# Row sums in the dense stage of a two-layer graph and expert kernel: from whole passes to 25 instructions with a sum each

### What is the reference?

```python
def _sqnorm(x):
    return jnp.sum(x * x, axis=-1, keepdims=True)
def mobius_add(x, y, c):
    x2, y2 = (_sqnorm(x), _sqnorm(y))
    xy = jnp.sum(x * y, axis=-1, keepdims=True)
    num = (1.0 + 2.0 * c * xy + c * y2) * x + (1.0 - c * x2) * y
    den = 1.0 + 2.0 * c * xy + c * c * x2 * y2
    return num / jnp.maximum(den, MIN_NORM)
...
u = expmap(agg, x, c)
h = mobius_matvec(weight, u, c)
b_ball = expmap0(jnp.broadcast_to(bias, h.shape), c)
h = mobius_add(h, b_ball, c)
h_tan = jax.nn.relu(logmap0(h, c))
h = expmap0(h_tan, c)
return project(h, c)
```

### Which lines change?

ScalarE squares each of the 25 blocks in an instruction of its own and lets it sum the row (`accum_out`) straight into the array of node numbers. Other products of rows are 25 instructions on VectorE, each multiplying one block and summing it; their products go to an unused stretch of `work`. VectorE's `total` passes and two multiplication passes drop out, and the clipped values' squares move from ScalarE to VectorE.

```diff
+        junk_d = work[0:BN, dense:dense + NB * D].rearrange("p (b f) -> p b f", f=D)
...
+            def squares(v, to):
+                for b in range(NB):
+                    last = act.activation(tmp3[:, b, :], v[:, b, :], ACT.Square, accum_out=to[:, b:b + 1])
+                return last
...
-            serve(lambda: act.activation(tmp3, X, ACT.Square))
+            serve(lambda: squares(X, sc[1]))
             serve(lambda: act.activation(sc[5][:, :], sc[5][:, :], ACT.Tanh))
-            serve(lambda: act.activation(tmp3, X, ACT.Square))
+            serve(lambda: squares(X, sc[10]))
             with act.Fori(0, NC) as i:
                 xT_copies(i, 0)
-            serve(lambda: act.activation(tmp3, X, ACT.Square))
+            serve(lambda: squares(X, sc[0]))
...
-            serve(lambda: act.activation(tmp3, X, ACT.Square))
-            serve(lambda: act.activation(X, X0, ACT.Square))
+            serve(lambda: squares(X, sc[0]))
...
-            ask(dve.memset(marks[:, 15:16], 0.0), lambda_and_q)
-            total(a2, tmp3)
-            do(tt(tmp3, X0, X, ALU.mult))
-            total(xa, tmp3)
+            def dots(v, w, to):
+                for b in range(NB):
+                    last = dve.tensor_tensor_reduce(out=junk_d[:, b, :], in0=v[:, b, :], in1=w(b), scale=1.0, scalar=0.0,
+                                                    op0=ALU.mult, op1=ALU.add, accum_out=to[:, b:b + 1])
+                do(last)
+
+            def beside_squares():
+                lambda_and_q()
+                dots(X0, lambda b: X[:, b, :], xa)
+
+            ask(dve.memset(marks[:, 15:16], 0.0), beside_squares)
...
-            total(u2, tmp3)
 
             def with_bias():
-                do(of_row(ball, X0, X))
-                total(mb, X0)
+                dots(X, lambda b: ball[0:BN, :], mb)
                 norm_of(xn, u2, t5)
 
             ask(dve.memset(marks[:, 15:16], 0.0), with_bias)
-            total(m2, tmp3)
...
-            ask(dve.memset(marks[:, 15:16], 0.0), lambda: do(ts(X0, X, 0.0, None, ALU.max)))
-            ask(dve.memset(marks[:, 15:16], 0.0), lambda: total(m2, tmp3))
-            total(mb, X)
+            def clipped():
+                do(ts(X0, X, 0.0, None, ALU.max))
+                dots(X0, lambda b: X0[:, b, :], mb)
+
+            ask(dve.memset(marks[:, 15:16], 0.0), clipped)
```

### Where does the old version spend its time?

The page is one execution under the profiler, slowest core; times in us unless marked ns, Lnnn a source line. Parts: engine busy times, 40 slices in busy tenths (PEclk is TensorE's granted clock), DMA queues, the critical chain, the costliest instruction groups (busy, mean ns, idle before and its releaser), DMA issues.

```text
span 2610.6 us, 41936 instructions
## 1 busy us (share of the span) xinstructions
PE 1709.0 (65%) x9654; PEld 1224.8 (47%) x9655; DVE 1728.5 (66%) x6181; ACT 1097.1 (42%) x3445; POOL 1612.1 (62%) x1586
## 2 busy tenths in 40 slices
PE   2567777777867405029986608888888888785291
PEld 2245555555645204025654405656666566564160
DVE  7777776777766785972223428878878778788251
ACT  3344444454443011211211007868777677672020
POOL 0466566566655888887777766656656565530525
PEclk7778788778777757557786758999989989997595
DMA  4233333333378610000000133333333335852353
GB/s 115 79 88 92 86 94 92 84 93 89 88 83 77 119 22 3 2 2 3 2 3 3 8 95 95 99 82 93 98 81 93 82 87 82 84 55 66 99 161 115
DMA packets 164176, 188.90 MB, mean 72 GB/s; under 512 B 89142, under 2 KB 130592, under 8 KB 163961
## 3 DMA queue, kind: packets, MB, share of 16 engines
q0 software_dynamic: 66816, 141.22, 28.0%
q1 hardware_dynamic: 83702, 31.43, 4.9%
q10 hardware_dynamic: 13444, 13.93, 1.7%
HBM read 156.49 MB, written 28.88 MB: 71 GB/s over the span
## 4 chain that ended last, share of the span: by engine, by line
PE 24%; DVE 18%; issue 16%; POOL 3%; DMA 3%; DVEq 3%; ACT 2%; SPq 0%; POOLq 0%; ACTq 0%
PE bank L733 5%; DVE work L1700 4%; PE bank L936 4%; PE bank L899 3%; DVE acc_all L1710 2%; PE bank L969 1%; PE bank L1030 1%; PE bank L1022 1%; POOL tmp_all L659 1%; POOL x_by_expert L640 1%; DMA work<-edges_by_src 1%; ACT rows L1194 1%; PE bank L825 1%; PE bank L970 1%; PE bank L967 1%
## 5 line engine op out<-in xcount | busy, mean ns | idle before, releaser
L591 POOL DMA_INDIRECT work<-table_gnn,small x496 | 484.4, 977 | 369.3 <-issue 176.5
L574 POOL DMA_INDIRECT edges_by_src<-stage_pay,stage_pos x400 | 543.3, 1358 | 121.9 <-issue 115.2
L1700 DVE TENSOR_REDUCE work<-bank 125x4 f32<-125x512 f32 x496 | 305.5, 685 | 81.0 <-PE bank L838 80.9
L753 PE MATMUL bank<-acc_all,work 125*128 x992 | 209.3, 310 | 180.3 <-DVE small L1548 179.3
L763 PE MATMUL bank<-work 128*125 128x257 f32 x992 | 295.1, 457 | 37.7 <-DVE work L1628 37.0
L763 PEld LDWEIGHTS bank<-work 128*125 128x125 f32 x992 | 222.0, 232 | 87.7 <-DVE work L1628 43.0
L1548 DVE CUSTOM_DVE_ANT_0 bank<-work,bank 128x256 f32<-128x256 f32 x496 | 200.0, 446 | 88.6 <-ACT small L1095 57.1
L615 POOL DMA_INDIRECT rows<-table_gnn,work x176 | 174.9, 994 | 130.1 <-PE bank L733 64.3
L1095 ACT ACTIVATE work<-bank 125x1024 bf16<-125x1024 bf16 (+4 forms) x179 | 103.3, 587 | 323.7 <-PE bank L883 149.9
L834 PE MATMUL bank<-work,ident_n 125*125 125x512 bf16 x496 | 205.5, 414 | 36.9 <-DVE work L1700 36.9
L753 PEld LDWEIGHTS bank<-acc_all,work 125*128 125x128 bf16 x992 | 90.6, 101 | 262.3 <-DVE small L1548 195.6
(11 more groups left out here) (493 smaller groups left out, 3831.6 us busy)
## 6 DMA issues: line engine op xcount, KB each, us to landing
work<-table_gnn,small POOLq DMA_INDIRECT x496
x_by_expert<-work ACTq DMA_DIRECT2D x1, 7168.0 KB, 23.9
tmp_all<-x_by_expert SPq DMA_DIRECT2D x14, 512.0 KB, 5.1
y_by_expert<-work SPq DMA_DIRECT2D x14, 512.0 KB, 3.2
edges_by_src<-stage_pay,stage_pos POOLq DMA_INDIRECT x400, 2.6
table_gnn<-rows ACTq DMA_DIRECT2D x1, 3295.9 KB
table_gnn<-rows ACTq DMA_DIRECT2D x1, 3137.2 KB
x_rows<-in_x_dram SPq DMA_DIRECT2D x1, 3125.0 KB
```

The costliest lines, as they stand in the source:

```text
L574: pool.indirect_dma_start(out=buckets[which], out_offset=bass.IndirectOffsetOnAxis(ap=stage_pos[par][:, c:c + 1], axis=0), in_=stage_pay[p ...
L591: pool.indirect_dma_start(out=far0[slot % 2][:, j, 0:S0], out_offset=None, in_=table0, in_offset=bass.IndirectOffsetOnAxis(ap=ebuf0[slot % ...
L753: mm = pe.matmul(bank[1 + j % 5][:, 0:S0], hot_n0[slot % 2][:, j * 128:(j + 1) * 128], parts0[q][:, bass.ds(blocks[j // SUB] * SP, S0)], s ...
L1700: dve.tensor_reduce(tile_max[slot % 2][:, j, :], bank[(slot * T + j) % 3][0:BN, :].rearrange("p (h e) -> p h e", h=H), AX.X, ALU.max).then ...
```

### How long did it take before?

| | |
|---|---|
| median of 3 runs | 2604.1 us (2598.0 to 2604.8) |
| the profiled execution: time, span | 2612.4 us, 2610.6 us |
| VectorE busy in the span | 1728.5 us (66%) |
| ScalarE busy | 1097.1 us (42%) |
| GpSimd busy | 1612.1 us (62%) |
| TensorE busy | 1709.0 us (65%) |
| dense stage that the change touches | 922 to 1113 us of the span |
| first GpSimd scatter issue, first gather of the second graph layer | 861 us, 1537 us |

### Did it help?

Run time went down by 0.58%.

The changed kernel took 2589.6 us (median of 7 runs, 2580.3 to 2594.8) against 2604.1 us (7 runs, 2598.0 to 2609.2), a ratio of 0.9942 with a 95% interval of 0.9925 to 0.9959. Measured again with the experiments, it came to 0.9942 (0.9920 to 0.9963). It is about 15 us faster. The profiled execution of the changed kernel took 2589.7 us (span 2587.9 us).

The account below looks back on a forecast made before the run. The prediction took the end of GpSimd's edge scatter as the bound: two removed product passes give back about 12.5 us, three runs of 25 two-operand instructions add 19.5 us, so 7 us later, 2611 us, range 2590 to 2622.

Parts of the forecast that it names:

- picture of what decides: At the second graph layer's start, the end of GpSimd's edge scatter counts, not the VectorE and ScalarE chain.
- The step that failed: Beside the scatter, three runs of 25 two-operand instructions hold GpSimd as blends do, 5.7 of 10 us, adding 19.5 us.
- the removed passes: Beside the scatter, two product passes go away, and with them about 12.5 us of GpSimd hold-up.
- strongest way to the other side: Accumulator reads leave GpSimd gaps, the runs hold nothing, only the product passes' 12.5 us go away: 2591.5 us.
- faster: Whole kernel faster by over 0.3%: chance 0.29.
- one-operand passes hold nothing: On VectorE beside the scatter, one-operand passes did not hold a GpSimd issue; no size given.
- The dense chain: Serial VectorE and ScalarE work of the dense stage: some 29 us less, but not thought to decide the second layer's start.
- The term mis-sized: On VectorE, a multiply-and-sum of one block takes 0.46 us plus part of its accumulator read, about 11.5 us for 25.
- A gate that was passed over: Before the second layer's first gather, the node table's write was issued 29 us before the scatter ended, so the scatter counts.

Follow-up runs that it names:

- products alone: The kernel before with its two product passes made by 25 multiply-and-sums each, squares and row sums kept as whole passes: ratio 1.0034 (1.0004 to 1.0065).

### Why was the prediction wrong?

The prediction was 2611 us, a little slower; the kernel takes 2589.6 us. Its picture of what decides held. One term, and with it the sign, was wrong.

**What decides.** While VectorE works through the dense stage, GpSimd issues the edge scatter, and the first gather of the second graph layer waits for that scatter. The main cause of the gain is that the change takes two whole product passes (125x6400 elements, two operands) away from VectorE, each of which held one of GpSimd's scatter issues. The number that shows it: with two such passes put back into the changed kernel, nothing else taken away, the scatter went from 654.8 to 668.9 us, the first gather came 14.1 us later and the time went from 0.9942 to 1.0002 of the kernel before. With only the chain of the kernel before made shorter (two row sums left out, scatter unchanged at 665.1 us) the time stayed at 0.9998. With only the multiply-and-sums of the change, it was 0.9939. The prediction had argued this from the kernel before: a first gather that waits for the loads of the scattered edges, and a table write issued 29 us before the scatter's end.

**The step that failed.** The prediction said that three runs of 25 two-operand multiply-and-sums would hold GpSimd as a run of 25 two-operand blends does, 5.7 of every 10 us, and add 19.5 us. They hold nearly nothing. Beside the three runs of the changed kernel 11 of 18 issues took 1.29 to 1.44 us in place of 1.18, in all about 2.5 us. In the kernel before, the first removed pass held an issue for 7.30 us and the second, in the bias part, for 7.70:

```profile
1039.11 6.82 DVE L1767 TENSOR_TENSOR acc_all<-rows,ball 125x6400 f32<-125x6400 f32 x1
```

```profile
1039.28 7.70 POOL L574 DMA_INDIRECT edges_by_src<-stage_pay,stage_pos  x1 [0.30 <-issue]
```

So the removed passes gave back (7.30 - 1.18) + (7.70 - 1.18) = 12.6 us, and the scatter should have lost about 10 us; it lost 10.6. That the two agree so well is partly luck: the holds by passes that both kernels have came out 3.2 us shorter in the changed kernel's profile, by where an issue happened to begin, and most of that went into a wait of 2 us between two issues and other small ones. The prediction named runs that hold nothing as its strongest way to the other side, 2591.5 us, and gave "faster" 0.29. The measured time is 2 us below that; the term it put at nothing is the end of the scatter, which an earlier table write shortens by 2.7 us (below).

**Why it failed.** It took two operands for the condition, as passes and blends both have them. The same block products made by plain multiplications held one issue for 6.75 us beside 25 instructions at the same pace; as multiply-and-sums they let every issue through. So neither the operands nor the length of an instruction explains it. Whether it is the custom instruction itself or the accumulator read of 0.08 us between two of them was not separated. The Trainium skill, SBUF — State Buffer, section "SBUF: two separate sides", says that a DVE operation with two SBUF inputs and a GpSimd operation that reads SBUF exclude each other for a whole instruction. The traces agree for whole passes: every issue that one held ended 1.04 to 1.07 us after the pass did. The multiply-and-sums of 0.42 us, beside which an issue was 0.1 to 0.26 us longer, do not contradict it. The plain block products (0.34 us each) and the blends (0.40 us each) do: where no other instruction followed them at once, they held an issue for 5 to 8 us, until 1.1 us after the last of the run, and the measurement decides. The same page, in "Who interferes with whom", has `tensor_tensor` among the operations that did not stall a DMA issued by GpSimd; here every such pass over 125x6400 that ran beside the scatter stalled one.

The prediction also had it that one-operand passes hold nothing. That is so for the row sums, and not for the clipping pass, which follows a run of blends that ended at 1093.37 us:

```profile
1093.42 3.62 DVE L1924 TENSOR_SCALAR acc_all<-rows 125x6400 f32<-125x6400 f32 x1
```

```profile
1086.02 11.09 POOL L574 DMA_INDIRECT edges_by_src<-stage_pay,stage_pos  x1 [0.30 <-issue]
```

The issue ended at 1097.11, 0.1 us after the clipping pass, where after blends alone, 1.05 us behind them, it would have ended some 2.7 us sooner; it is so in all ten profiles. Both kernels have this pass, so it does not bear on the gain.

**The dense chain.** It was forecast 29 us shorter and got 37.5 us shorter. The term mis-sized is the multiply-and-sum: 11.5 us for 25 were taken from another line's 0.46 us with a PSUM operand, and 8.9 us were measured, three times 2.6 = 8 us. All that is beside the point for the time: a chain made 27 us longer again in the changed kernel left the gather where it was (662.4 against 662.6 us after the scatter's start).

**A gate that was passed over.** The table was taken as being out of the way. In fact the kernel before was nearly balanced. By the sums of the runs the gather comes no sooner than 8 us after the scatter's end, nor than 35.5 us after the table's issue (a figure from one gather), and the two stood 1.3 us apart. With the product passes' hold-up gone but the dense chain as long as before, the gather waited 20.4 us for the table and came 6.1 us earlier, where the scatter had ended 15.6 us earlier; the kernel was no faster (1.0034). The multiply-and-sums pay because they move both gates. An early table write also frees the last scatter landings: the loads of the scattered edges were issued 7.0 us after the scatter's end in the kernel before, and 4.1 us after it in the changed kernel; with products alone, where the table write was late too, it was 7.3 us, and 4.1 in all others. From the last issue's end to the gather it took 10.9 us before and 8.2 us after. With 10.6 us of scatter these 2.7 us make the 13.3 us by which the gather came earlier, close to the 14.5 us of the medians.

**What stays open.** The gathers come where the gates put them, but three kernels' times do not follow their gathers. With ScalarE's squares split alone the gather came 6.9 us earlier and the kernel took 0.9909; with plain block products it came 0.2 us earlier and the kernel took 0.9927 (4 runs each). The one with products alone was slower than they say. Much of it lies after the gate, in code that all share: from the first gather to the end it took between 1062 and 1089 us over the ten profiled executions, and 1069 and 1081 us in two of the same changed kernel, a spread as large as the gain. From the first to the last gather of the second layer it took 770 to 772 us at a mean granted TensorE clock of 0.92 to 0.93 in the profiled executions with the squares split alone and with plain block products, 774 and 788 us at 0.92 and 0.91 in two executions of the changed kernel, and 795 us at 0.90 in that with the multiply-and-sums alone.

Times go with the mean granted clock within one kernel too: the kernel before took 2596.3 us in the execution with 0.797 and 2619.4 to 2620.2 us in the three with 0.787, so by estimate 2.4 us for each 0.001. The executions with split squares had 0.7945 in the mean, those with plain block products 0.794, those with products alone 0.787, and those of the kernel before beside them 0.7905. By that estimate this is 8 to 10 us for each of the three, about half of what is unexplained (17, 19 and 15 us). The same caution holds for the kernels that show the gain: the changed kernel and the one with the multiply-and-sums alone had 0.793 and 0.792 in the mean, the kernel before beside them 0.790 and the two without a gain 0.790 and 0.791. So what the profiles place surely is the 12 to 14 us by which the gather moves. Whether the change sets the clock or chance does, and whether the squares bring anything of their own, was not settled.

### What carries over to other kernels?

Ask for each stage which other engine's work runs beside it and ends later: here an edge scatter on GpSimd, 665 us long, hid 27 us of VectorE's chain. Price a VectorE instruction by what it does to GpSimd's DMA issues too, and take that price from a row with the same kind of instruction: three runs of plain products made the scatter 13.3 us longer than three of multiply-and-sums over the same data. Where two paths end within a few microseconds, a change that moves only one gives little or nothing.

### What did the runs show of the hardware that was not expected?

- Beside a run of 25 multiply-and-sums with both operands in SBUF GpSimd issues its indirect DMAs in 1.17 to 1.44 us each. Runs of 25 plain products of the same blocks at 0.34 us each hold one for 5.05 to 6.75 us, and one pass of 6.8 us holds one for 6.4 to 7.9 us.
- Once GpSimd is held beside back-to-back two-operand instructions, it stays held until 1.1 us after the run is over, although each instruction lasts only 0.34 to 0.40 us. The first issues beside such a run still pass, in 1.17 to 1.43 us.
- A one-operand `tensor_scalar` pass over 125x6400 (3.62 us) held an issue until its end, where issues beside row-sum passes (6.82 us) took 1.17 to 1.19 us.
- 25 multiply-and-sums of 125x256 with their accumulator reads take 8.9 us on VectorE, 0.346 us each; 25 ScalarE squares with sums take 10 us, 0.40 us each.
